# Slice sums as three one-pass products of rounded parts, with rows dealt to partitions in runs

**Trace summary.** How to read it: one execution, slowest core, us unless ns; L and a number is a source line. 1 busy time by engine, 2 the same in 40 slices (tenths; PEclk the granted TensorE clock), 3 DMA queues, 4 the chain that set the end, 5 groups by cost and what they waited for, 6 DMA issues and landing times.

```text
span 962.2 us, 18549 instructions
## 1 busy us (share of the span) xinstructions
PE 905.0 (94%) x5953; PEld 704.8 (73%) x5953; DVE 703.2 (73%) x1441; ACT 696.0 (72%) x1156; POOL 205.6 (21%) x152
## 2 busy tenths in 40 slices
PE   6769999999999999999999999999999997789998
PEld 6647677777777777767677767677777775568998
DVE  5989466878787868696969696968787877536334
ACT  4358698878788888888888888887879796543320
POOL 0063001222131313131313040404031324200000
PEclk9869999999999999999999999999999999879999
DMA  6858999999999999999999999999999974176844
GB/s 198 353 206 339 409 403 408 375 401 386 404 387 405 388 401 386 404 385 409 380 408 383 410 382 410 381 409 384 406 385 404 388 246 154 45 246 204 252 121 110
DMA packets 128840, 326.04 MB, mean 339 GB/s; under 512 B 7816, under 2 KB 46088, under 8 KB 128800
## 3 DMA queue, kind: packets, MB, share of 16 engines
q1 hardware_dynamic: 103984, 301.41, 82.0%
q10 hardware_dynamic: 24816, 24.12, 7.2%
HBM read 301.39 MB, written 24.12 MB: 338 GB/s over the span
## 4 chain that ended last, share of the span: by engine, by line
PE 69%; DVE 19%; issue 6%; ACT 3%; DMA 2%; POOL 1%; ACTq 0%; DVEq 0%; SPq 0%; POOLq 0%
PE acc L1071 38%; PE pair L1071 12%; PE tp L1154 9%; PE pST L1071 5%; DVE mask L1530 4%; DVE r L1765 3%; PE tp L1215 2%; DVE lg L1767 2%; ACT adjT L938 2%; DVE r L1774 2%; PE tp L1444 1%; DVE vst L1489 1%; DMA swl<-slice_weights_scratch 1%; DVE xst L1483 1%; DMA xs<-in_x_dram 1%
## 5 line engine op out<-in xcount | busy, mean ns | idle before, releaser
L938 ACT ACTIVATE adjT<-tp 128x1024 fp32r<-128x1024 uint8 x512 | 493.4, 1034 | 79.9 <-PE acc L1071 51.2
L1071 PE MATMUL acc<-adjT,ghi 128*128 128x512 f32 x1024 | 432.1, 422 | 14.5 <-ACT adjT L938 10.5
L1071 PE MATMUL acc<-adjT,glo 128*128 128x512 f32 x1024 | 402.5, 393 | 0.0
L1530 DVE TENSOR_SCALAR mask<-adj 128x2048 uint8<-128x2048 int32 x256 | 337.1, 1327 | 57.1 <-PE tp L1154 55.2
L1071 PEld LDWEIGHTS acc<-adjT,ghi 128*128 128x128 f32 x1024 | 193.3, 189 | 65.0 <-ACT adjT L938 23.0
L1071 PEld LDWEIGHTS acc<-adjT,glo 128*128 128x128 f32 x1024 | 193.8, 189 | 35.8 <-issue 3.6
L1154 PEld LDWEIGHTS tp<-identb,mask 128*128 128x128 bf16 x2048 | 117.4, 98 | 74.7 <-issue 62.2
L1154 PE MATMUL tp<-identb,mask 128*128 128x128 bf16 x2048 | 159.7, 221 | 2.1 <-DVE flag L1620 2.1
L711 POOL TENSOR_TENSOR sw<-es,r 128x1024 f32<-128x1024 f32 x29 | 76.5, 2640 | 170.4 <-DVE r L1776 170.4
L683 POOL TENSOR_TENSOR c<-c,expo 128x8 f32<-128x8 f32 x16 | 26.3, 1641 | 268.8 <-ACT c L856 268.8
L1765 DVE TENSOR_REDUCE r<-pair 128x16 f32<-128x1024 f32 x29 | 35.4, 1220 | 50.7 <-PE pair L1071 50.7
(11 more groups left out here) (349 smaller groups left out, 988.7 us busy)
## 6 DMA issues: line engine op xcount, KB each, us to landing
adj<-in_adj_dram SPq DMA_DIRECT2D x128, 2048.0 KB, 11.3
slice_weights_scratch<-sw ACTq DMA_DIRECT2D x15, 1024.0 KB, 12.3
swl<-slice_weights_scratch SPq DMA_DIRECT2D x11, 1024.0 KB, 5.9
xs<-in_x_dram SPq DMA_DIRECT2D x16, 256.0 KB, 6.5
xin<-in_x_dram ACTq DMA_DIRECT2D x16, 256.0 KB, 14.7
x_scratch<-x ACTq DMA_DIRECT2D x16, 256.0 KB, 10.1
inT<-slice_weights_scratch SPq DMA_DIRECT2D x4, 1024.0 KB, 8.3
out_dram<-lg SPq DMA_DIRECT2D x16, 256.0 KB, 2.4
```

Of the source, the lines that this page charges most:

```text
L938: act.activation(adjT[:, n % NAT, :], tp8[m % NTP][:, n % GPM, :], ACT.Copy, bias=-FLOOR)\
L1071: return pe.matmul(out_ap, lhsT, rhs, start=start, stop=stop)
L1530: ts(mask[:, h % NMB, :, :], adjb[q % NBUF].rearrange("p (a h j) -> p a h j", a=TA, h=MPQ)[:, :, h % MPQ, :], 0, FLOOR, ALU.is_gt, ALU.add ...
```

**Old kernel.**

- median of 3 runs: 963.11 us (961.59 to 963.91)
- profiled execution, its own time: 963.93 us
- its span: 962.2 us
- PE busy: 905.0 us (94%), 5953 matmuls
- DVE busy: 703.2 us (73%)
- ACT busy: 696.0 us (72%)
- POOL busy: 205.6 us (21%)
- DMA: 326.04 MB, mean 339 GB/s
- granted TensorE clock, mean: 0.975

**Task.**

```python
x = x + gnn(layernorm(x), adj)                       # attention over adj
xn = layernorm(x)
fx = (xn @ W_fx.T + b_fx)                            # rows x heads x 64
xm = (xn @ W_x.T + b_x)
sw = softmax((xm @ W_slice.T + b_slice) / temp)      # slice weights, rows x heads x 64
st = einsum('bhnc,bhng->bhgc', fx, sw) / (sw.sum(2) + 1e-05)[..., None]
ot = hydra(st)                                       # the mixer
x = x + einsum('bhgc,bhng->bhnc', ot, sw) @ out_w.T + out_b
```

**Patch.** Blocks 0 to 13 no longer use a float32 product for the slice sums. POOL copies x1n to float32r (rowH) and subtracts that from x1n (rowL); after each half of the slice weights POOL also copies that half to float32r (swH), and DVE subtracts that from the weights (swL). PE adds rowL x swH, rowH x swL and rowH x swH into pST: three one-pass products per tile. The first half of a block is summed at slot 30, and the second at slot 3 of the next. Blocks 14 and 15, after the stream, keep the float32 product. Apart from this, the views of x, adj, x1, sw and out now give each partition four neighbouring rows (`p a` for `a p`), and the order of rows in a block changes with them in loads and stores. Buffers were moved to make place. The diff, without the moves of other buffers, the new semaphores and the general branch:

```diff
@@ -74,6 +74,9 @@
 SUMS = (24, 29)
 WEIGHTS = (24, 29)
 SLICES = (27, 28, 31, 31)
+ROWS_SPLIT = 9
+LOWER = (28, 1)
+SPLIT_SLICES = (30, 3)
 CHAIN_A = 16
 CHAIN_B = 5
 
@@ -153,6 +156,9 @@
         accS = sb("accS", [P, ROWS])
         STacc = accS
         xin = sb("xin", [P, TA, D])
+        over = ExitStack()
+        rowH = sb("rowH", [P, TA, D], F32R, over)
+        over.close()
...
+        split = ExitStack()
+        sb("below_split", [P, 16384], F32, split)
+        swH = sb("swH", [P, PAIR, H * G], F32R, split)
+        swL = sb("swL", [P, PAIR, H * G], F32R, split)
+        rowL = sb("rowL", [P, TA, D], F32R, split)
+        split.close()
         top = ExitStack()
...
-        x_v = x.rearrange("(s a p) d -> s p a d", a=TA, p=P)
+        x_v = x.rearrange("(s p a) d -> s p a d", a=TA, p=P)
         xp_v = x.rearrange("(s c p t) d -> s p c t d", c=TA // 2, p=P, t=2)
-        adj_v = adj.rearrange("(s a p) (q j) -> s q p a j", a=TA, p=P, j=STEP)
-        x1_v = x1_d.rearrange("(s a p) d -> s p a d", a=TA, p=P)
-        sw_v = sw_d.rearrange("(s a p) g -> s p a g", a=TA, p=P)
-        out_v = out.rearrange("(s a p) d -> s p a d", a=TA, p=P)
+        adj_v = adj.rearrange("(s p a) (q j) -> s q p a j", a=TA, p=P, j=STEP)
+        x1_v = x1_d.rearrange("(s p a) d -> s p a d", a=TA, p=P)
+        sw_v = sw_d.rearrange("(s p a) g -> s p a g", a=TA, p=P)
+        out_v = out.rearrange("(s p a) d -> s p a d", a=TA, p=P)
...
-            def slice_weights(e, a):
+            def split_rows(e):
+
+                wait_pool(s_x1n, e + 1)
+                wait_pool(s_sl, PAIR * e + 1)
+                pool.tensor_copy(rowH[:, :, :], x1n[:, :, :]).then_inc(s_rw, 1)
+                wait_pool(s_rw, 2 * e + 1)
+                pool.tensor_tensor(rowL[:, :, :], x1n[:, :, :], rowH[:, :, :].bitcast(F32), ALU.subtract).then_inc(s_rw, 1)
+
+            def round_weights(e, a):
+
+                wait_pool(s_sw, TA * e + PAIR * a + PAIR)
+                wait_pool(s_sl, PAIR * e + a + 1)
+                pool.tensor_copy(swH[:, :, :], sw[:, PAIR * a:PAIR * a + PAIR, :]).then_inc(s_swH, 1)
+
+            def slice_weights(e, a, general=False):
 
                 sw = slice_buffer(e)
                 if a == 0 and sw is not sw_late:
                     wait_pool(s_swo, 16 * e)
-                    wait_pool(s_st, e)
+                    if general:
+                        wait_pool(s_st, e)
+                    else:
+                        wait_pool(s_swL, PAIR * e)
                 wait_pool(s_rs, PAIR * e + a + 1)
                 _, es, r8 = softmax_buffers(e, a)
                 pool.tensor_tensor(hg2(sw[:, PAIR * a:PAIR * a + PAIR, :]), hg2(es[:, :, :]),
@@ -718,13 +751,17 @@
                 if n == 26:
                     sigmoid_roots(e)
 
-            def second(e, n):
+            def second(e, n, general=False):
                 if n == 3:
                     deviation(e)
                 if n == 5:
                     keep_factor(e)
+                if n == ROWS_SPLIT and not general:
+                    split_rows(e)
                 if n in WEIGHTS:
-                    slice_weights(e, WEIGHTS.index(n))
+                    slice_weights(e, WEIGHTS.index(n), general)
+                    if not general:
+                        round_weights(e, WEIGHTS.index(n))
...
-                mm(pST[:, :], zeros[:, :], WcH[:, :].bitcast(F32), start=True, stop=False)
+                mm(pST[:, :], zeros[:, :], WcH[:, :].bitcast(F32), start=True, stop=False).then_inc(s_sl, 1)
...
-                    last.then_inc(s_st, 2 if closes else 1)
+                    last.then_inc(s_st, NSB if closes else 1)
+
+            def split_slices(e, p):
+
+                pe.wait_ge(s_rw, 2 * e + 2)
+                pe.wait_ge(s_swL, PAIR * e + p + 1)
+                for i in range(PAIR):
+                    a = PAIR * p + i
+                    mm(pST[:, :], rowL[:, a, :], swH[:, i, :], start=False, stop=False)
+                    mm(pST[:, :], rowH[:, a, :], swL[:, i, :], start=False, stop=False)
+                    last = mm(pST[:, :], rowH[:, a, :], swH[:, i, :], start=False, stop=False)
+                last.then_inc(s_sl, 1)
 
             def first(e, n):
                 if n == 6:
                     aggregate(e)
 
-            def second(e, n, sums):
+            def second(e, n, sums, general=False):
                 if n == 9:
                     turn_x1n(e)
                 if n in LOGITS:
                     logits(e, LOGITS.index(n), sums)
-                for a in range(TA):
-                    if n == SLICES[a]:
-                        slices(e, a)
+                if general:
+                    for a in range(TA):
+                        if n == SLICES[a]:
+                            slices(e, a)
+                elif n == SPLIT_SLICES[0]:
+                    split_slices(e, 0)
...
-                        if behind > 1 and n < NG - 1:
+                        if behind > 2 and n == SPLIT_SLICES[1]:
+                            split_slices(s - 3, 1)
+                        if behind > 1:
                             second(s - 2, n, s)
...
-                        if behind > 1 and n == NG - 1:
-                            second(s - 2, n, s)
 
...
-                with pe.Fori(2, NSB - 1) as s:
-                    stream(s, 2, False)
-                stream(NSB - 1, 2, True)
+                stream(2, 2, False)
+                with pe.Fori(3, NSB - 1) as s:
+                    stream(s, 3, False)
+                stream(NSB - 1, 3, True)
...
                 logits(d, 0, e)
+                split_slices(d - 1, 1)
...
@@ -1742,12 +1795,19 @@
                 def layernorm(self):
                     dve.wait_ge(s_rt2, self.e + 1)
                     x1n = normed(self.e)
-                    if x1n is not x1n_late:
+                    if self.general:
                         wait(dve, s_st, self.e)
+                    elif x1n is not x1n_late:
+                        wait(dve, s_rw, 2 * self.e)
                     for a in range(TA):
                         last = ts(x1n[:, a, 1:D], x1[:, a, 1:D], mv[:, a, 0:1], c4[:, R_SD, a:a + 1],
                                   ALU.subtract, ALU.mult)
                     last.then_inc(s_x1n, 1)
+
+                def lower_weights(self, a):
+                    dve.wait_ge(s_swH, PAIR * self.e + a + 1)
+                    tts(swL[:, :, :], sw[:, PAIR * a:PAIR * a + PAIR, :], swH[:, :, :].bitcast(F32), ALU.subtract)\
+                        .then_inc(s_swL, 1)
...
+                    if n == LOWER[0] and not self.general:
+                        self.lower_weights(0)
...
+                        if second > 1 and n == LOWER[1]:
+                            Second(s - 3).lower_weights(1)
                         if second:
                             b.at(n)
                         a.at(n)
-                stream(1, False, False)
-                with dve.Fori(2, NSB - 1) as s:
-                    stream(s, True, False)
-                stream(NSB - 1, True, True)
+                stream(1, 0, False)
+                stream(2, 1, False)
+                with dve.Fori(3, NSB - 1) as s:
+                    stream(s, 2, False)
+                stream(NSB - 1, 2, True)
                 b, a, z = Second(NSB - 2), First(NSB - 1), Second(NSB - 1)
                 b.sinh()
                 b.residual()
                 b.statistics()
+                Second(NSB - 3).lower_weights(1)
```

More of the change, by code:

```diff
@@ L212, in gnn_ffn @@
         gs.close()
+        split = ExitStack()
[4 more added lines that the diff above has]
+        split.close()
         top = ExitStack()
-        sb("below_top", [P, 18552], F32, top)
+        sb("below_top", [P, 18944], F32, top)
         fc = sb("fc", [P, DI], F32, top)
-        heads = sb("heads", [P, DI], F32, top)
         cw = sb("cw", [P, 6, 3], F32, top)
@@ L288, in gnn_ffn @@
         fcx = ab(G)
-        yT = z6(KC)
-        yq = z6(KC)
+        heads = ab(DI)
+        yT = heads[:, 0:KC * G].rearrange("p (a b) -> p a b", a=KC)
+        yq = heads[:, KC * G:DI].rearrange("p (a b) -> p a b", a=KC)
         rms = ab(G)
@@ L407, in gnn_ffn @@
         s_st = sem("st_product")
+        s_rw = sem("x1n_rows_split")
+        s_swH = sem("swH_ready")
+        s_swL = sem("swL_ready")
+        s_sl = sem("split_slices_done")
         s_zero = sem("zeroes_made")
@@ L802, in _ @@
                     for n in range(NG):
-                        second(e, n)
+                        second(e, n, True)
                 prepare_mixer()
@@ L1331, in _ @@
                     for n in range(NG):
-                        second(s, n, s + 1)
+                        second(s, n, s + 1, True)
                 for k in range(TAIL_ITEMS):
@@ L1704, in _, with __init__ @@
             class Second:
-                def __init__(self, e):
-                    self.e, self.link = e, Chain(che2, e, CHAIN_B)
+                def __init__(self, e, general=False):
```

(3 more changed lines are left out.)

**After the run.** The kernel now needs 6.7% more time.

The changed kernel takes 1027.68 us (median of 4 runs, 1025.0 to 1029.31) where the kernel before takes 962.62 us beside it: a ratio of 1.0672, with a 95% interval of 1.0644 to 1.0701. It is 65 us slower. Its profiled span is 1026.5 us, and the mean granted clock of TensorE fell from 0.975 to 0.953.

What follows compares the result with a forecast made beforehand. TensorE was taken to bound nearly all of each block, so cheaper slice sums would count in full: 963 - 8.7 (slice sums) - 2 (slice-weight load at the end), about 953 us, between 944 and 968.

Steps and rivals of the forecast that it cites:

- TensorE ends the block nearly everywhere, and what the slice sums cost counts in full.: Sixteen-block stream: 46.4 us blocks run through TensorE's products except about 15 us; slice sums lie outside that, counting in full.
- the stretch in which the prediction had VectorE lead: About 15 us per block in which the logits' maximum, subtraction and mask on VectorE lead the chain.
- the 0.62 us per block that the prediction counted as gained: TensorE's slice sums, first 14 blocks: 2 x (1.72 - 1.41) = 0.62 us per block, 8.7 us less in all.
- Their size the prediction had right (1.41 us): Six one-pass products of 512 columns on TensorE hold the chain for 1.41 us, against 1.72 for four old records.
- VectorE and GpSimd have room.: Per block, VectorE's two added subtractions, 2.4 us, fit in its waits for TensorE; GpSimd has room for four operations.
- a term that the prediction put at 0: The added VectorE and GpSimd operations in each stream block: they fit in existing room, so nothing was added to the time.
- The strongest way to the other side: VectorE awaits GpSimd's rounding, next block's residual starts 5 us later: 1.5 us per block more, about 983 us; slower 0.17.
- The dealt rows gain 2 us at the end.: After the stream, one slice-weight load holds the chain 8.8 us; contiguous four-row loads and stores gain 2 us of it.
- That no adjacency load holds the stream: In the stream VectorE waits for no adjacency load, so the dealt rows buy nothing there.

**Why the prediction was wrong.**

The prediction said 953 us, 10 us faster; the kernel took 1027.68 us, 65 us slower. (Its terms, 963 - 8.7 - 2, give 952.3 us.)

**The main cause.** The change makes the slice weights of a block's second half late, and the late weights stop ScalarE, and through it TensorE. ScalarE issues the store of these weights in its own order at the end of each block, ahead of the first mask copies of the next block and of the copy of the finished sum out of PSUM, without which TensorE can't start that block. With only that store moved, to slot 5 of the next block, and all else of the change kept, the kernel took 971.48 us for 1027.68: 56 of the 65 us. TensorE's wait at the boundary fell from 2.8 to 0.5 us per block, and its granted clock no longer fell behind it.

**"TensorE ends the block nearly everywhere, and what the slice sums cost counts in full."** This step failed first. The chain of waits of the kernel before shows TensorE busy with slice products at the boundary, and so it was, but only one engine stands in a chain at a time. Beside it ran a second chain just as long: sums on VectorE, weights on GpSimd, the store in ScalarE's order, three mask copies, the copy of the sum. The last two float32 products of a block (1.72 us) ended as that copy did (432.23 and 432.63 us), so they filled a wait. With them left out of the kernel before it took 974.13 us instead of 964.19, and a block whose clock stayed full took 46.45 us, for 46.44 with them. A third product of the four, at slot 27, stood inside the stretch in which the prediction had VectorE lead, and filled a wait too: without it TensorE waited 1.45 us for a mask copy instead of 0.59, and went on at the same time, 4.61 us behind the second reduction of the logits. So for at least three of the four products nothing of the 0.62 us per block that the prediction counted as gained could show. The six one-pass products of the second half were put at slot 3 of the next block, where TensorE has nothing to wait for, and there their 1.37 us count in full. Their size the prediction had right (1.41 us); that they replace work which had cost nothing it had not.

**"VectorE and GpSimd have room."** Over a block they have: in the changed kernel VectorE still waits 9.4 us per block for TensorE (3.8 us before masks, 5.6 us before what it reads of the logits and the means). But the room is elsewhere. The first subtraction stands between the logits and the sums of the second half, in the one stretch where VectorE leads the chain. It costs 1.13 us there, and GpSimd's cast lengthens the masks beside it by 0.63 us: the sums begin 6.42 us behind the logits' second reduction, for 4.66 us before. With the subtraction moved behind the sums, the same work took 998.97 us, 29 us less. So a term that the prediction put at 0 was 1.76 us per block, and nearly all of it (1.73 us) reaches TensorE's start of the next block, since no slack was left at the boundary.

**The strongest way to the other side** was named as VectorE standing for GpSimd's second cast, and the next block's rows coming late. That wait is there, 0.9 us in a block, but it isn't what costs: TensorE waits 2.9 us in all, once, for normed rows, and with the store moved VectorE's wait is the same 13.1 us in all while 56 us are gone. Late weights do cost, but by way of ScalarE's store.

**What the prediction left out.** After a wait of about 3 us TensorE ran at a granted clock of 0.50 for some 3 us, from about 1 us after it took up work, which cost 1.60 us per block (the same first products and transposes took that much longer). The sum of a block is then 1.73 us (late weights), 1.37 us (products put where they count) and 1.60 us (clock): 4.70 of the 4.71 us measured, and 66 us over 14 blocks. The wait behind the fallen clock, 2.96 us, has two parts: the 1.73 us of late weights, and about 1.1 us in which slice products had run before.

**"The dealt rows gain 2 us at the end."** Alone they gave 0.9986 (0.9965 to 1.0007) of the kernel before, which neither shows nor excludes 2 us. In the traces the one load of slice weights held the chain for 7.76 us with the rows dealt, for 8.78 before: about 1 us, half of what was counted. That no adjacency load holds the stream was right.

What stays open: the fourth float32 product, at slot 28, stood in TensorE's chain for 0.91 us ahead of the same boundary, so the reading is that it was free as well; no run left it out.

**What to carry to other kernels.**

Before work is counted as saved, ask what the engine would do in its place: look for a second chain that ends at the same moment, by following the releaser of the next instruction back through every engine's order, DMA issues included. Here a store that waited for GpSimd's weights held all that stood behind it in ScalarE's order, and cost 56 us; such an issue belongs where its data has long been ready. Room on an engine counts by stretch: 1.13 us of one subtraction, in front of what led the chain, reached TensorE in full, though the same engine waited 9.4 us elsewhere in the block.

**What the runs showed of the hardware.**

A wait of TensorE was followed by a lower granted clock, though not each time. In the changed kernel the granted clock fell to 0.50 about 1 us after a wait of 2.96 us, and the same eight products took 3.04 instead of 2.09 us; with the store moved it stayed at 1.00 after a wait of 0.39 us. In the two runs with waits of about 1.8 us it fell at some boundaries and not at others, and the length of the wait did not decide it: with the subtraction moved it fell after 1.83 us and stayed after 1.86 us, with the products left out it fell after 1.78 us and stayed after 1.75 us. So a wait can cost more than its length: here 1.60 us beside 2.96.

Operations of DVE and POOL took longer here where they overlapped. Beside the added cast on POOL, a mask that else takes 1.2 us took 1.83 us. POOL's small power operation, which begins as the cast ends, took longer beside the new subtraction on DVE; the row of all 16, before and then after (busy, mean ns):

```profile
L688 POOL TENSOR_TENSOR c<-c,expo 128x8 f32<-128x8 f32 x16 | 29.8, 1863 | 11.2 <-ACT yy L866 11.2
```

```profile
L704 POOL TENSOR_TENSOR c<-c,expo 128x8 f32<-128x8 f32 x16 | 50.5, 3158 | 11.2 <-ACT yy L903 11.2
```

The Trainium skill, "SBUF — State Buffer", section "SBUF: two separate sides", says that the two engines share a pair of ports as an exclusive lock, which a VectorE operation with two SBUF inputs also takes against a GpSimd operation that reads SBUF. The trace agrees in kind for the power operation: it took 3.44 us (median) beside the subtraction, which has two SBUF inputs, and 2.62 us with the subtraction moved behind the sums. That leaves 2.62 us against 1.84 before, which no run takes apart; nor does one show why the mask, which has a single input tensor, grew beside the cast.
